# One vision-tower layer on one core: the patch embedding as three float32r products, and the class token's attention as partial rows on column groups

**Profile.** One profiled execution on the slowest core, in us unless ns is written; L12 is line 12 of the kernel. 1 busy time (PEld: TensorE's weight loads), 2 busy tenths in 40 slices (PEclk: granted clock), 3 DMA queues, 4 the chain that ended last, 5 costly groups with the idle time before them and its releaser, 6 DMA issues.

```text
span 90.0 us, 2259 instructions
## 1 busy us (share of the span) xinstructions
PE 80.1 (89%) x849; PEld 65.4 (73%) x849; DVE 62.5 (69%) x178; ACT 61.7 (69%) x101; POOL 46.7 (52%) x64
## 2 busy tenths in 40 slices
PE   5999999999999999989999996999999697973920
PEld 5978787579999998989779883567878482632710
DVE  1210039751899999799408999898998978999720
ACT  2302075556479999798999969999799257695900
POOL 7936984959819991767933055320223404127200
PEclk9999999999999999999999999999999999999997
DMA  2999999999530303340000000000000000031212
GB/s 33 340 312 395 419 423 427 415 419 422 203 115 23 122 10 72 88 93 7 0 0 0 7 0 0 0 7 0 0 7 0 0 0 4 4 76 41 22 44 73
DMA packets 5983, 10.40 MB, mean 116 GB/s; under 512 B 2867, under 2 KB 4180, under 8 KB 5460
## 3 DMA queue, kind: packets, MB, share of 16 engines
q1 hardware_dynamic: 5690, 10.05, 31.1%
q10 hardware_dynamic: 282, 0.20, 0.8%
HBM read 9.17 MB, written 1.08 MB: 114 GB/s over the span
## 4 chain that ended last, share of the span: by engine, by line
PE 43%; DVE 23%; issue 13%; POOL 10%; ACT 7%; POOLq 0%; DVEq 0%; ACTq 0%
PE bank L502 9%; PE bank L400 8%; DVE rs L655 5%; PE bank L444 4%; PE bank L509 4%; DVE rc L655 4%; PE bank L382 4%; PE bank L335 3%; POOL g2q L1255 3%; PE bank L364 3%; PE bank L493 2%; POOL sc L1218 2%; PE bank L292 2%; ACT rc L1059 2%; POOL rstd L1194 2%
## 5 line engine op out<-in xcount | busy, mean ns | idle before, releaser
L1194 POOL TENSOR_TENSOR rstd<-rstd,mhalf 128x2 f32<-128x2 f32 (+2 forms) x10 | 6.5, 650 | 16.3 <-DVE rstd L717 12.7
L400 PE MATMUL bank<-wo_sb,oT 128*128 128x256 f32 x64 | 14.8, 383 | 0.1
L400 PEld LDWEIGHTS bank<-wo_sb,oT 128*128 128x128 f32 x64 | 11.8, 190 | 1.9 <-issue 0.3
L502 PE MATMUL bank<-xw_sb 128*128 128x256 f32 x48 | 12.4, 418 | 0.0
L502 PEld LDWEIGHTS bank<-xw_sb 128*128 128x128 f32 x48 | 10.0, 214 | 1.5
L1210 POOL TENSOR_TENSOR qr<-rc,rs 128x256 f32<-128x256 f32 x8 | 7.2, 896 | 4.1 <-DVE rs L655 4.1
L1255 POOL TENSOR_SCALAR g2q<-rc 128x512 bf16<-128x512 f32 x6 | 3.8, 628 | 6.2 <-ACT rc L1059 6.0
L655 DVE TENSOR_TENSOR rs<-bank,tab_sb 128x512 f32<-128x512 f32 x10 | 6.8, 679 | 0.0
L655 DVE TENSOR_TENSOR rc<-bank,tab_sb 128x512 f32<-128x512 f32 x10 | 6.7, 670 | 0.0
L975 ACT COPY kb<-kr 32x544 f32<-32x544 f32 x8 | 5.3, 663 | 2.0 <-DVE kr L876 1.9
L335 PE MATMUL bank<-yT_hi,wq_hi 128*128 128x256 f32 x32 | 6.5, 284 | 0.0
(11 more groups left out here) (156 smaller groups left out, 209.1 us busy)
## 6 DMA issues: line engine op xcount, KB each, us to landing
xw_sb<-in_xw SPq DMA_DIRECT2D x6, 384.0 KB, 5.6
wq_sb<-in_wq SPq DMA_DIRECT2D x2, 512.0 KB, 8.7
raw_gate<-in_w_gate SPq DMA_DIRECT2D x1, 1024.0 KB, 10.2
raw_up<-in_w_up SPq DMA_DIRECT2D x1, 1024.0 KB, 12.2
raw_down<-in_w_down SPq DMA_DIRECT2D x1, 1024.0 KB, 14.2
wo_sb<-in_wo SPq DMA_DIRECT2D x1, 1024.0 KB, 16.1
wvk_sb<-in_wvk SPq DMA_DIRECT2D x1, 512.0 KB, 7.7
v_scratch<-v_sb SPq DMA_DIRECT2D x4, 128.0 KB
```

The lines of the kernel that those rows point to most:

```text
L400: last = nc.tensor.matmul(bank[7][:, 0:C], oT[:, t % 2, k // R, k % R, :], wo_sb[:, k // R, k % R, :], start=k == 0, stop=k == 2 * R - 1)
L502: last = nc.tensor.matmul(bank[t - 1][:, 0:C], xw_sb[:, c, tcols(t)], xw_sb[:, c, TOK:TOK + C], start=c == 0, stop=c == FC - 1)
L1194: nc.gpsimd.tensor_tensor(rstd[0:n, t, i, 1 + i:2 + 2 * i], rstd[0:n, t, i, 0:1 + i], mhalf[0:n, 0:1 + i], ALU.pow).then_inc(done, 1)
```

**Old kernel.**

| what | before |
|---|---|
| time, median of 3 | 91.65 us |
| time of the profiled execution | 91.88 us |
| its span | 90.0 us |
| PE busy | 80.1 us (89%), 849 instructions |
| DVE busy | 62.5 us (69%) |
| ACT busy | 61.7 us (69%) |
| POOL busy | 46.7 us (52%) |
| granted TensorE clock, mean | 0.995 of full speed |
| DMA | 10.40 MB, 116 GB/s over the span |

**Task.**

```python
# 32 images of 16 patches with 768 features, 256 channels, 16 query heads on 4 key/value heads of 64
h = einsum('bnf,of->bno', patches, W) + b + pos_emb            # 512 tokens, all float32
h = concatenate([cls_tok of each image, h], axis=1)            # the class token is row 0
h = h + attention(layernorm(h))       # RoPE, causal: the class token sees itself alone
h = h + ffn(layernorm(h))             # ternary weights, 8-bit rounded activations, SiLU
```

**Patch.** The first chunk is still multiplied in float32. ScalarE rounds the other five to float32r (`round_input`), VectorE takes the rests (`rest_of_input`), and each is multiplied as three float32r products. The last two chunks, no longer three, are worked off tile by tile. VectorE writes the normalised tiles (`norm1`), which ScalarE did before. The class token's value and key rows come out of one set of matmuls on four groups of 32 columns and one transposition. `sum_wo` is gone: eight matmuls with a 32-column stationary operand make the four groups' partial rows, ScalarE copies them with a factor 1/32, and a product with ones adds them. `project(6)` and `rotate(6)` come after the first scores, the weights' absolute sums are spread among ScalarE's earlier work, and the lists of the later stages are reordered.

```diff
-BY_TILE = 3
+BY_TILE = 2
...
-        wo_sum = sb("wo_sum", [P, 2, C])
+        parts = sb("parts", [P, C])
...
             for c in range(FC):
                 sp.dma_start(xw_sb[:, c, :], xw[c]).then_inc(ld_x[c], 16)
-                if c == 2:
-                    sp.dma_start(pw_sb[:, :, :], pw).then_inc(ld_pw, 16)
+            sp.dma_start(pw_sb[:, :, :], pw).then_inc(ld_pw, 16)
...
                     for c in range(CC):
-                        last = nc.tensor.matmul(bank[6][0:1, 0:C], yT_cls[:, c, :], wv_sb[:, c, :],
-                                                start=c == 0, stop=c == CC - 1)
+                        for q in range(P // QR):
+                            last = nc.tensor.matmul(bank[6][q * QR:(q + 1) * QR, 0:P], yT_cls[:, c, :],
+                                                    wvk_sb[:, q // 2, c, q % 2 * P:(q % 2 + 1) * P],
+                                                    start=c == 0, stop=c == CC - 1)
...
+            def attend_class(free):
+                pe.wait_ge(*free)
+                pe.wait_ge(ld_wo, 16)
+                pe.wait_ge(vT_ready, 1)
+                for gp in range(2):
+                    for r in range(R):
+                        last = nc.tensor.matmul(bank[7][r * QR:(r + 1) * QR, 0:C], vT[:, gp, :],
+                                                wo_sb[:, gp, r, :], start=gp == 0, stop=gp == 1)
+                last.then_inc(parts_psum, 1)
...
-                    pe.wait_ge(wo_summed, R - 1)
-                    pe.wait_ge(vT_ready, 1)
-                    for gp in range(2):
-                        last = nc.tensor.matmul(bank[7][:, 0:C], vT[:, gp, :], wo_sum[:, gp, :],
-                                                start=gp == 0, stop=gp == 1)
+                    last = nc.tensor.matmul(bank[7][:, 0:C], ones[:, :], parts[:, :], start=True, stop=True)
...
-                    pe.wait_ge(ld_x[c], 16)
-                    last = nc.tensor.matmul(bank[t - 1][:, 0:C], xw_sb[:, c, tcols(t)],
-                                            xw_sb[:, c, TOK:TOK + C], start=c == 0, stop=c == FC - 1)
+                    if c == 0:
+                        pe.wait_ge(ld_x[0], 16)
+                        nc.tensor.matmul(bank[t - 1][:, 0:C], xw_sb[:, 0, tcols(t)], xw_sb[:, 0, TOK:TOK + C],
+                                         start=True, stop=False)
+                        continue
+                    hi, lo = (v[:, c - 1, :].bitcast(F32R) for v in (xw_hi, xw_lo))
+                    pe.wait_ge(x_hi_ready, c)
+                    for i, (x, w) in enumerate(three((hi, lo), (hi, lo))):
+                        if i == 1:
+                            pe.wait_ge(x_lo_ready, c)
+                        last = nc.tensor.matmul(bank[t - 1][:, 0:C], x[:, tcols(t)], w[:, TOK:TOK + C],
+                                                start=False, stop=c == FC - 1 and i == 2)
...
+            def rest_of_input(c):
+
+                dve.wait_ge(x_hi_ready, c)
+                nc.vector.tensor_tensor(xw_lo[:, c - 1, :].bitcast(F32R), xw_sb[:, c, :], xw_hi[:, c - 1, :],
+                                        ALU.subtract).then_inc(x_lo_ready, 1)
...
+            def round_input(c):
+
+                act.wait_ge(ld_x[c], 16)
+                nc.scalar.copy(xw_hi[:, c - 1, :].bitcast(F32R), xw_sb[:, c, :]).then_inc(x_hi_ready, 1)
...
+            def copy_parts():
+
+                act.wait_ge(parts_psum, 1)
+                nc.scalar.activation(parts[:, :], bank[7][:, 0:C], ACT.Identity, scale=1.0 / QR)\
+                    .then_inc(parts_ready, 1)
...
             rotate(1)
-            sum_wo(1)
+            copy_yT_lo(4)
             rotate(2)
-            sum_wo(2)
             rotate(3)
-            sum_wo(3)
             rotate(4)
...
-            project(6)
-            attend_out(0, (vT_ready, 1))
+            attend_class((v_ready, TILES))
+            values(4)
             scores(1)
+            attend_out(0, (parts_ready, 1))
             scores(2)
...
+            project(6)
             project(7)
             project(8)
```

More of the change, by code:

```diff
@@ L99, in build @@
             [("sc", [P, TILES, PAIRS * GK], F32), ("ex", [P, TILES, PAIRS * GK], F32)])
+        (xw_hi,), (qr,) = share([("xw_hi", [P, FC - 1, TOK + C], F32)], [("qr", [P, 2, B, R, N], F32)])
+        (xw_lo,), (pT, oT, g2q) = share(
+            [("xw_lo", [P, FC - 1, TOK + C], F32)],
+            [("pT", [KROWS, 2, PAIRS * P], F32), ("oT", [P, 2, 2, R, P], F32), ("g2q", [P, 2, INNER], BF16)])
         (yT_lo,), (g2T,) = share([("yT_lo", [P, CC, TOK], F32)], [("g2T", [P, 2, IC, P], BF16)])
@@ L254, in _ @@
                 sp.wait_ge(v_ready, t + 1)
-                dst = v_dram[TOK:TOK + 1, :] if t == 0 else v_dram[(t - 1) * P:t * P, :]
-                sp.dma_start(dst, v_sb[0:rows(t), t, :]).then_inc(v_stored, 16)
+                if t == 0:
+                    sp.dma_start(v_dram[TOK:TOK + 1, :].rearrange("a (h n) -> (a h) n", n=P),
+                                 v_sb[0:2 * QR:QR, 0, 0:P]).then_inc(v_stored, 16)
+                else:
+                    sp.dma_start(v_dram[(t - 1) * P:t * P, :], v_sb[:, t, :]).then_inc(v_stored, 16)
             sp.wait_ge(vb_zero, 1)
@@ L315, in values, with transpose_class @@
                 last.then_inc(v_psum, 1)
+            def transpose_class():
+                pe.wait_ge(h_ready, 2)
+                pe.wait_ge(v_ready, 1)
+                nc.tensor.transpose(bank[1][:, 0:P], v_sb[:, 0, 0:P], eyef[:, :]).then_inc(kc_psum, 1)
             def project(s):
@@ L512, in _ @@
                     embed(t, (c,))
+            for t in PATCH:
+                embed(t, range(FC - BY_TILE, FC))
             pe.wait_ge(ld_eyef, 16)
             transpose_y(0)
-            for t in range(1, 4):
-                embed(t, range(FC - BY_TILE, FC))
-            embed(4, range(FC - BY_TILE, FC - 2))
             transpose_y(1)
-            embed(4, range(FC - 2, FC))
-            transpose_y(2)
             pe.wait_ge(ld_wvk, 16)
             values(0)
[L523 to L528, removed]
+            values(1)
+            transpose_class()
+            transpose_y(2)
+            project(0)
+            values(2)
             transpose_y(3)
[L530 to L533, removed]
             pe.wait_ge(ld_wq[0], 16)
             project(1)
+            transpose_y(4)
             project(2)
             values(3)
-            values(4)
             pe.wait_ge(ld_wq[1], 16)
@@ L557, in _ @@
                 .then_inc(tot_psum, 1)
+            pe.wait_ge(ld_wo, 16)
+            pe.wait_ge(const_ready, NCONST)
+            project(6)
             project(7)
@@ L571, in _ @@
             gate_up(0)
+            mix(3)
+            transpose_xq(1, (sg_ready, 1))
             transpose_probs(4, (pT_ready, 3))
-            transpose_xq(1, (sg_ready, 1))
-            mix(3)
             gate_up(1)
+            attend_out(3, (h1_ready, 3))
             mix(4)
-            attend_out(3, (h1_ready, 3))
             transpose_xq(2, (sg_ready, 3))
-            transpose_g2(0, (pT_ready, 4))
             gate_up(2)
@@ L582, in _ @@
             spread_largest(2)
+            transpose_xq(3, (sg_ready, 5))
+            transpose_g2(0, (pT_ready, 4))
+            gate_up(3)
+            down(0, (oT_ready, 8))
             transpose_g2(1, (g2T_ready, 2))
-            transpose_xq(3, (sg_ready, 5))
-            down(0, (oT_ready, 8))
-            gate_up(3)
+            transpose_xq(4, (sg_ready, 7))
+            gate_up(4)
             transpose_g2(2, (h1_ready, 5))
-            transpose_xq(4, (sg_ready, 7))
             down(1, (oT_ready, 8))
-            gate_up(4)
             down(2, (h1_ready, 5))
@@ L630, in variance, with norm1 @@
                     .then_inc(var_ready, 1)
-            def mean_shift(t):
+            def norm1(t):
                 n = rows(t)
                 dve.wait_ge(rstd_ready, t + 1)
-                nc.vector.tensor_scalar(rstd[0:n, t, 0, 2:3], stats[0:n, t, 0, 6:7],
-                                        rstd[0:n, t, 0, 1:2], -1.0, ALU.mult, ALU.mult)\
-                    .then_inc(shift_ready, 1)
+                if t >= 2:
+                    dve.wait_ge(yT_psum, t - 1)
+                nc.vector.tensor_scalar(y_sb[0:n, t % 2, :], h_sb[0:n, t, :], stats[0:n, t, 0, 6:7],
+                                        rstd[0:n, t, 0, 1:2], ALU.subtract, ALU.mult).then_inc(y_ready, 1)
             def copy_yT_lo(t):
@@ L670, in rotate @@
                     .then_inc(k_rotated, 1)
[L672 to L679, removed]
             def mask_scores(t):
@@ L852, in _ @@
             nc.vector.tensor_copy(eyeb[:, :], eyef[:, :]).then_inc(const_ready, 1)
-            mean_shift(0)
+            rest_of_input(1)
+            norm1(0)
+            rest_of_input(2)
+            rest_of_input(3)
+            rest_of_input(4)
+            rest_of_input(5)
             add_pos(1)
@@ L856, in _ @@
             add_pos(2)
-            spread(2)
```

(143 more changed lines are left out.)

29 lines of the change are left out of this document (8 added, 21 removed).

**After the run.** The kernel now needs 4.6% more time.

The changed kernel takes 96.02 us (median of 4 executions) against 91.67 us of the kernel before, measured beside it: a ratio of 1.0459, with a 95% interval of 1.0385 to 1.0534. It is slower.

What follows compares the result with a forecast made beforehand. TensorE was taken to bound the front, then VectorE's rotations up to 34.3 us. A first rotation about 2.5 us earlier plus 1.8 us put the last key half about 4 us earlier; 3.3 us kept gave 88.3 us, range 86.3 to 90.9.

Steps and rivals of the forecast that it cites:

- The price of the split embedding: Embedding: five roundings on ScalarE, about 0.9 us each, and five subtractions on VectorE, about 1 us each, mostly hidden behind the chunks' arrival.
- VectorE's norms: Front: writing the normalised tiles on VectorE gives back part of the embedding's gain; first rotation still about 2.5 us earlier.
- Without the three sums of output weights: Rotations on VectorE: dropping three sums of some 0.6 us each lying between them gains VectorE a further 1.8 us.
- The class token's eight matmuls: TensorE: spread over four column groups that can run side by side, about 1 us, what the two replaced ones cost.
- A loss among the first scores: Between 36 and 52 us, with TensorE and ScalarE nearly full, project(6) lands with 1.4 us, so not all gain arrives.
- The faster embedding itself: Embedding on TensorE: twenty float32 matmuls become float32r products, saving 0.1 us each, 2.0 us in all.
- The way to a slower time that was named: Front: rounding, subtraction and norms add some 4 us net to VectorE, delaying the first rotation 2 us; time 92.6 us.

**Why the prediction was wrong.**

The forecast was 88.3 us, with 0.85 on faster; the kernel takes 96.02 us against 91.67 us. The main cause is the layer norm's move to VectorE: there it is a `tensor_scalar` over 256 elements per row, and this waits until the instruction that GpSimd is running has ended. The class token's norm, one row of 256 elements, took 2.93 us beside a 3.51 us zeroing by GpSimd; it held back the next input subtraction, let TensorE idle for 2.01 us, and with the norms of three tiles (1.35 to 1.38 us instead of 0.42 us) put the first rotation at 27.12 us instead of 23.12 us. That is 4.0 of the 4.4 us that the profiled span grew, with the fall of TensorE's clock behind the idle time in it (0.5 to 0.8 us by an estimate). It is shown by one edit: with only the form of the class token's norm changed, to a `scalar_tensor_tensor`, it took 0.47 us beside the same zeroing, the first rotation came 3.6 us earlier, and the ratio to the kernel before fell from 1.046 (1.038 to 1.053) to 1.018 (1.004 to 1.033). With all norms on ScalarE the first rotation came at 21.68 us and the ratio was 1.009. The Trainium skill, page "SBUF — State Buffer", section "Who interferes with whom", states the rule: VectorE and GpSimd share one pair of SBUF ports, a VectorE instruction that streams a single SBUF operand over both of its ports needs that pair, and "Whoever issues first gets the shared pair for the whole instruction". The trace agrees: the norms at 7.25, 18.34 and 21.11 us end 0.14 to 0.15 us after GpSimd's instruction.

The change had also moved that zeroing ahead of GpSimd's position sum, whose data came at 10.65 us; behind it, as in the kernel before, it would not have run yet when the norm began at 7.25 us. No run put it back, so what the class token's norm costs with the old order on GpSimd isn't shown.

Point by point:

- The price of the split embedding, five roundings on ScalarE at about 0.9 us and five subtractions on VectorE at about 1 us: right, 0.83 and 0.94 us. (The 0.68 us sum behind the second figure isn't of the same size, as was said; it has 512 columns and the subtraction 768, and scaled up it gives 1.0 us.) So were the float32r products (one every 0.12 us at full clock) and, once the wait was gone, the end of the embedding at 14.9 us with the class token's norm alone changed (forecast 14.5).
- VectorE's norms were to give back only a part of the embedding's gain: the last tile 2.7 us earlier, the first rotation still 2.5 us earlier. This is the step that failed. It leaves the norms 0.2 us on the path, as bare work, without asking what GpSimd does at that moment; they took 7.4 us for five. The first rotation began 4.0 us later, and 5.4 us later than with all norms on ScalarE (21.68 us).
- Without the three sums of output weights VectorE was to gain a further 1.8 us among the rotations: also wrong, and by a second mechanism. In the changed kernel the way from the first rotation to the last key half stayed at 11.2 us: two transposed tiles' rests (0.41 us each) moved in, and a key subtraction took 1.0 us longer beside GpSimd's subtractions. In the kernel before with the class attention alone, where neither happens, the way shortened by only 0.3 us, since VectorE then waited 0.99 and 0.41 us for TensorE's projections. The projections were the next limit, just behind the sums.
- The class token's eight matmuls at about 1 us: right, 1.07 us on four column groups. The product with ones that adds their rows, 0.70 us more on TensorE, was left out.
- A loss among the first scores, where project(6) now lies with 1.4 us: 1.0 us more passed between the product over the absolute sums and the first mix; the reordered later lists gave 1.1 us back.
- The faster embedding itself: once the norms were back on ScalarE, undoing the split cost 0.6 us at the first rotation and 0.2 to 0.5 us at the end, which the intervals don't separate from nothing. The 2.0 us forecast for TensorE shrank to half a microsecond: its last product began at 15.0 us with the split and at 15.5 us without. And tile 4's add stands in VectorE's list behind the work on tiles 1 to 3 (19.61 us), so an early end of the embedding isn't used.
- The way to a slower time that was named, VectorE's chain in the front delaying the first rotation by 2 us, had the right place and half the size; its reason, 4 us of added work, was not the one.

With the norms on ScalarE, the last value tile earlier and one absolute sum moved, the changed kernel is level with the kernel before (0.996, interval 0.991 to 1.001). So even with these two repairs the remaining parts of the change add up to nothing that could be measured, where 3.3 us were forecast.

**What to carry to other kernels.**

Before an elementwise operation moves to VectorE, look at what GpSimd is running at that moment: the norms here, of a form with one operand as wide as the row, lasted to 0.15 us past the end of GpSimd's instruction, so a long zeroing there is the worst neighbour. Another form (0.47 us beside the same zeroing) or ScalarE (0.60 us a norm) is the way out. The trace has no idle row for it; look for rows several times longer than another of their size whose ends coincide with GpSimd's. And work taken out of a queue gains only up to the next wait behind it: ask what the engine would wait for if the work were gone.

**What the runs showed of the hardware that was not expected.**

- The hold works both ways. GpSimd's position sum took 3.58 us instead of 0.73 us beside four input subtractions of VectorE that ran back to back (10.10 to 13.64 us). In the run with the class token's norm in another form it came into a gap between two of them: it took 0.73 us, and the subtraction behind it 1.40 us instead of 0.96 us. In the kernel before, the combinations on GpSimd beside `sum_wo` took 1.12 to 1.19 us; with the sums gone they took 0.74 us.
- Not every `tensor_scalar` is held: a mean shift of one element took 0.20 us at 6.89 us, beside a zeroing that ran from 6.17 to 9.68 us.
- A two-operand VectorE instruction isn't free of it either: a key subtraction with both operands in SBUF took 1.46 us instead of 0.43 us beside GpSimd's subtractions. Beside GpSimd's zeroing, which reads nothing, the two-operand norm wasn't held (0.47 us). The Trainium skill, page "SBUF — State Buffer", section "Who interferes with whom", says that an instruction with two SBUF inputs contends with a GpSimd instruction that reads SBUF and not with one that only writes; both observations agree with it.
- After 2.01 us of idle time and about 1 us of work, TensorE's granted clock fell to the lower level for some 3 us (products every 0.21 us instead of 0.12 us). It came back while TensorE worked on.
